# Row maxima of the global attention: carried by DMA through memory, kept in three banks, twelve steps ahead

### What is the reference?

```python
xn = _group_norm(x, gn_scale, gn_bias)
qkv = jnp.einsum('bhwc,cd->bhwd', xn, w_qkv)
qkv = qkv.reshape(B, H * W, N_HEADS, 3 * hd)
q, k, v = jnp.split(qkv, 3, axis=-1)
atten = jnp.einsum('bihd,bjhd->bijh', q, k) * scale
atten = jax.nn.softmax(atten, axis=2)
res = jnp.einsum('bijh,bjhd->bihd', atten, v)
```

### What was edited?

The identity, its copy, the four matmuls, their bank (`row_ps`) and the copy of the rows are gone. The columns of the maxima go into a 128x32 tile, VectorE turns it in blocks of 32x32, and the queue of SyncE stores the result in memory and reads it back into two rows of `q_hm` (`rows`); the constant row is set once. The freed bank becomes a third one for maxima. `EARLY` goes from 8 to 12, so the columns are made after step 3 of a block where it was step 7. In `attend` of TensorE the values of each half follow that half's scores and maxima.

```diff
-    EARLY = 8
-    COL_STEP, ROW_STEP, COPY_STEP = 7, 8, 9
+    EARLY = 12
+    COL_STEP = KP - EARLY - 1
+    MX = 3
...
     D_LOWS, P_LOWS = lows(KP - 1)
+    ITEMS = 2 * UNITS
+    WHOLE = ITEMS // MX * MX
+
+    def bank_of(i):
+
+        return i % MX if i < WHOLE else i - WHOLE
+
+    def items_read(i):
+
+        if i >= MX:
+            return i - MX + 1
+        last = max(x for x in range(ITEMS) if bank_of(x) == bank_of(i))
+        return last + 1 - ITEMS
...
-        max_cols = ph.sb("max_cols", [P, QT, P], F16)
+        max_cols = ph.sb("max_cols", [P, 32], F16)
+        max_rows = ph.sb("max_rows", [P, 32], F16)
...
-        mx = [ph.ps(f"mx{x}", [P, 512]) for x in range(2)]
+        mx = [ph.ps(f"mx{x}", [P, 512]) for x in range(MX)]
-        row_ps = ph.ps("row_ps", [P, GT])
...
-            sp.dma_start(idf[:, :], ident).then_inc(consts_in, 16)
+            def rows(mj):
+
+                u, q0 = mj // QB % 2, mj % QB * GT
+                sp.wait_ge(cols_ready, mj + 1)
+                sp.dma_start(row_max[mj % 2], max_rows[:, :]).then_inc(cols_out, 16)
+                sp.wait_ge(cols_out, 16 * (mj + 1))
+                for r in range(2):
+                    dst = q_hm[u][hd + r:hd + r + 1, q0:q0 + GT].rearrange("o (t b p) -> o t b p", t=QT, p=32)
+                    src = row_max[mj % 2].rearrange("(b o t) p -> o t b p", b=P // 32, t=QT)[r:r + 1]
+                    sp.dma_start(dst, src).then_inc(rows_in, 16)
+
             for n in range(2):
                 load(n, n)
-            for n in range(HEADS):
-                u = n % 2
-                b, h = n // heads, n % heads
+            sp.wait_ge(consts, CONSTS)
+            rows(0)
+            for done in range(HEADS * QB + 1):
+                if done < HEADS * QB:
+                    rows(done + 1)
+                if done == 0 or done % PER_STORE:
+                    continue
+                n, part = (done - 1) // QB, (done - 1) % QB // PER_STORE
+                u, b, h = n % 2, n // heads, n % heads
                 img = out[b * S:(b + 1) * S, h * hd:(h + 1) * hd].rearrange("(t p) f -> p t f", p=P)
-                for part in range(STORES):
-                    tiles = slice(part * S // P // STORES, (part + 1) * S // P // STORES)
-                    sp.wait_ge(block_out, QB * n + (part + 1) * QB // STORES + FREE)
-                    sp.dma_start(img[:, tiles, :], o_head[u][:, tiles, :]).then_inc(head_stored[u], 16)
-
-                if n + 2 <= HEADS:
+                tiles = slice(part * PER_STORE * QT, (part + 1) * PER_STORE * QT)
+                sp.wait_ge(block_out, done + FREE)
+                sp.dma_start(img[:, tiles, :], o_head[u][:, tiles, :]).then_inc(head_stored[u], 16)
+
+                if done % QB == 0 and n + 2 <= HEADS:
                     load(n + 2, u)
...
             def max_half(base, k, x, u, q0):
 
                 tq, c = k // KC, k % KC
-                if not (isinstance(base, int) and base + k < 1):
-                    pe.wait_ge(mx_read, 2 * (base + k) + x - 1)
-                pe.matmul(mx[x][:, :], q_hl[u][:, bass.ds(q0 + tq * P, P)],
+                i = 2 * k + x
+                if not (isinstance(base, int) and 2 * base + items_read(i) <= 0):
+                    pe.wait_ge(mx_read, 2 * base + items_read(i))
+                pe.matmul(mx[bank_of(i)][:, :], q_hl[u][:, bass.ds(q0 + tq * P, P)],
                           k_hh[u][:, (2 * c + x) * 512:(2 * c + x + 1) * 512],
                           start=True, stop=True).then_inc(mx_ready, 1)
-
-            def max_rows(mj):
-                pe.wait_ge(cols_ready, mj + 1)
-                for tq in range(QT):
-                    last = pe.matmul(row_ps[:, tq * P:(tq + 1) * P], max_cols[:, tq, :], id16[:, :],
-                                     start=(tq == 0), stop=(tq == QT - 1), skip_group_check=True)
-                last.then_inc(rows_ready, 1)
...
-            def values(j, kp, u):
+            def values(j, kp, h, u):
                 d, p = lows(kp)
-                if by_dve(kp):
+                if h in by_dve(kp):
                     pe.wait_ge(low_dve, j * D_LOWS + d + LOW_START)
-                pe.wait_ge(low_pool, j * P_LOWS + p + LOW_START)
-                if kp == 0:
+                else:
+                    pe.wait_ge(low_pool, j * P_LOWS + p - (len(by_pool(kp)) - 1 - by_pool(kp).index(h)) + LOW_START)
+                if kp == 0 and h == 0:
                     pe.wait_ge(sums_out, j + FREE)
...
-                if kp == KP - 1:
+                kt, done = 2 * kp + h, kp == KP - 1 and h == 1
...
+                if done:
                     last.then_inc(block_done, 1)
...
                     else:
                         if kp + AHEAD == KP:
-                            pe.wait_ge(q_ready, j + 2)
+                            pe.wait_ge(rows_in, 32 * (j + 2))
                         next_scores = ((j + 1) * KP, kp + AHEAD - KP), ahead[0]
                     for h in range(2):
                         score_half(*next_scores[0], h, *next_scores[1])
                         max_half((j + n) * UNITS, k, h, *ahead[n - 1])
-                    values(j, kp, u)
-                    if kp == ROW_STEP:
-                        max_rows(j + 1)
+                        values(j, kp, h, u)
...
-            max_rows(0)
-            pe.wait_ge(q_ready, 1)
+            pe.wait_ge(rows_in, 32)
             pe.wait_ge(head_loaded[0], 16 * (LOADS - FIRST))
...
 
             def max_to_cols(mj, steps):
                 dve.wait_ge(mx_read, (mj + 1) * 2 * UNITS)
                 steps.link(dve.tensor_reduce(neg_max[:, :], part_max[:, :, :], AX.X, ALU.max, negate=True))
-                steps.link(dve.tensor_scalar(max_cols[:, :, hd], neg_max[:, :], 1.0 / STAT, None, ALU.mult))
-                dve.scalar_tensor_tensor(max_cols[:, :, hd + 1], neg_max[:, :], 1.0 / STAT, max_cols[:, :, hd],
-                                         ALU.mult, ALU.subtract).then_inc(cols_ready, 1)
-
-            def rows_to_q(mj, u, q0):
-                dve.wait_ge(rows_ready, mj + 1)
-                dve.tensor_copy(q_hm[u][hd:P, bass.ds(q0, GT)], row_ps[hd:P, :]).then_inc(q_ready, 1)
+                if not (isinstance(mj, int) and mj == 0):
+                    dve.wait_ge(cols_out, 16 * mj)
+                steps.link(dve.tensor_scalar(max_cols[:, 0:QT], neg_max[:, :], 1.0 / STAT, None, ALU.mult))
+                steps.link(dve.scalar_tensor_tensor(max_cols[:, QT:2 * QT], neg_max[:, :], 1.0 / STAT, max_cols[:, 0:QT],
+                                                    ALU.mult, ALU.subtract))
+                dve.transpose(max_rows[:, :], max_cols[:, :]).then_inc(cols_ready, 1)
...
                     reduce_half((j + n) * UNITS, k, 0)
@@ -810,8 +825,6 @@
                     else:
                         low(j + 1, 0)
                     reduce_half((j + n) * UNITS, k, 1)
-                    if kp == COPY_STEP:
-                        rows_to_q(j + 1, u_next, q_next)
                     if kp == COL_STEP:
                         max_to_cols(j + 1, steps)
...
 
             for u in range(2):
                 dve.memset(k_lc[u][hd:P, :], 0.0).then_inc(zeroed, 1)
-            dve.memset(max_cols[:, :, :], 0.0).then_inc(zeroed, 1)
+            dve.memset(max_cols[:, :], 0.0).then_inc(zeroed, 1)
             dve.wait_ge(zeroed, 3)
 
-            dve.memset(max_cols[:, :, hd + 2:hd + 3], shift).then_inc(consts, 1)
             for u in range(2):
+                dve.memset(q_hm[u][hd:P, :], shift).then_inc(consts, 1)
                 dve.memset(k_lc[u][hd:hd + 3, :], STAT).then_inc(consts, 1)
-            dve.wait_ge(consts, 4)
-            dve.sem_inc(consts, 1)
             for k in range(UNITS):
                 for x in range(2):
                     reduce_half(0, k, x)
             max_to_cols(0, Chain(dve, dve_steps, 0))
-            rows_to_q(0, 0, 0)
             for k in range(EARLY):
                 for x in range(2):
                     reduce_half(UNITS, k, x)
```

More of the change, by code:

```diff
@@ L498, in _, with global_attention_phase @@
             split(GROUPS - 1)
-def global_attention_phase(nc, name, qk, v, ident, out, heads, scale):
+def global_attention_phase(nc, name, qk, v, row_max, out, heads, scale):
     S = H * W
@@ L545, in global_attention_phase @@
     D_LOWS, P_LOWS = lows(KP - 1)
+    ITEMS = 2 * UNITS
[7 more added lines that the diff above has]
+        return last + 1 - ITEMS
     with Phase(nc, name) as ph:
-        idf = ph.sb("ident", [P, P])
-        id16 = ph.sb("ident16", [P, P], F16)
         q_hl = [ph.sb(f"q_hl{u}", [P, S], F16) for u in range(2)]
@@ L564, in global_attention_phase @@
         st = [ph.ps(f"st{k}", [P, 2, GT]) for k in range(ST)]
-        mx = [ph.ps(f"mx{x}", [P, 512]) for x in range(2)]
+        mx = [ph.ps(f"mx{x}", [P, 512]) for x in range(MX)]
         o_ps = ph.ps("o_ps", [P, 512])
-        row_ps = ph.ps("row_ps", [P, GT])
-        consts_in = ph.sem("consts_in")
         zeroed = ph.sem("zeroed")
```

(45 more changed lines are left out.)

### What does the profiler show before the change?

The page is one execution under the profiler, slowest core; times in us unless marked ns, Lnnn a source line. Parts: engine busy times, 40 slices in busy tenths (PEclk is TensorE's granted clock), DMA queues, the critical chain, the costliest instruction groups (busy, mean ns, idle before and its releaser), DMA issues. The chain is left out here.

```text
span 5199.5 us, 135422 instructions
## 1 busy us (share of the span) xinstructions
PE 4538.5 (87%) x49113; PEld 2950.6 (57%) x49113; DVE 3860.0 (74%) x7312; ACT 3768.8 (72%) x5816; POOL 2448.8 (47%) x3042
## 2 busy tenths in 40 slices
PE   6799979996765788879767999999999999999997
PEld 4466646663533466656543566656665666566666
DVE  7799976663226789834356888888888888888883
ACT  5699954441216989956434799989998999899992
POOL 4433323330003634333145566666666666666664
PEclk9999989998777899989878899999999999999999
DMA  5666522116265567522267101010101010010106
GB/s 168 180 135 139 114 72 61 54 47 175 60 185 161 178 144 150 106 86 84 89 198 218 30 4 38 4 36 4 38 4 38 4 35 7 15 25 5 37 5 200
DMA packets 561524, 433.35 MB, mean 83 GB/s; under 512 B 226587, under 2 KB 542109, under 8 KB 549533
## 3 DMA queue, kind: packets, MB, share of 16 engines
q1 hardware_dynamic: 550173, 411.97, 30.8%
q10 hardware_dynamic: 11008, 16.78, 0.9%
HBM read 268.91 MB, written 159.74 MB: 82 GB/s over the span
## 5 line engine op out<-in xcount | busy, mean ns | idle before, releaser
L639 POOL TENSOR_TENSOR ga_p_lo<-ga_p,ga_p_hi 128x512 f16<-128x512 f32 x1281 | 1459.6, 1156 | 803.9 <-DVE ga_p_lo L800 745.5
L781 DVE TENSOR_REDUCE ga_part_max<-ga_mx 128x1 f32<-128x512 f32 x2096 | 1377.8, 686 | 173.0 <-PE ga_mx L655 162.6
L750 ACT ACTIVATE ga_p<-ga_st 128x1024 f32<-128x1024 f32 x1027 | 1051.0, 1023 | 245.2 <-PE ga_st L673 185.0
L753 ACT ACTIVATE ga_p_hi<-ga_st 128x1024 f16<-128x1024 f32 x1026 | 1045.6, 1019 | 0.7 <-issue 0.7
L655 PE MATMUL ga_mx<-ga_k_hh,ga_q_hl 128*128 128x512 f16 x2096 | 809.4, 386 | 66.9 <-DVE ga_part_max L781 43.1
L691 PE MATMUL ga_o_ps<-ga_v,ga_p_hi 128*128 128x65 f16 x8192 | 859.3, 193 | 6.9 <-issue 4.0
L693 PE MATMUL ga_o_ps<-ga_v,ga_p_hi 128*128 128x64 f16 x8192 | 861.3, 195 | 0.0
L695 PE MATMUL ga_o_ps<-ga_v,ga_p_lo 128*128 128x65 f16 x8192 | 856.7, 192 | 0.0
L691 PEld LDWEIGHTS ga_o_ps<-ga_v,ga_p_hi 128*128 128x128 f16 x8192 | 761.4, 96 | 97.5 <-issue 15.3
L693 PEld LDWEIGHTS ga_o_ps<-ga_v,ga_p_hi 128*128 128x128 f16 x8192 | 760.4, 97 | 58.6 <-issue 6.1
L671 PE MATMUL ga_st<-ga_q_hl,ga_k_hh 128*128 (+1 forms) x2054 | 781.8, 381 | 11.5 <-issue 10.4
(11 more groups left out here) (236 smaller groups left out, 8615.3 us busy)
## 6 DMA issues: line engine op xcount, KB each, us to landing
qk_local<-f_qks SPq DMA_DIRECT2D x128, 256.0 KB, 2.7
l_q<-qk_local SPq DMA_DIRECT2D x128, 256.0 KB, 5.1
l_k<-qk_local SPq DMA_DIRECT2D x128, 256.0 KB, 7.8
v_local<-f_vs SPq DMA_DIRECT2D x32, 520.0 KB, 3.6
att_local<-l_o SPq DMA_DIRECT2D x64, 256.0 KB
t_a<-att_local SPq DMA_DIRECT2D x32, 512.0 KB
x<-t_y SPq DMA_DIRECT2D x128, 128.0 KB
f_x<-x SPq DMA_DIRECT2D x32, 512.0 KB, 4.4
```

The costliest lines, as they stand in the source:

```text
L639: pool.tensor_tensor(p_lo[kp % RING][:, h, :], p32[kp % RING][:, h, :], p_hi[kp % RING][:, h, :], ALU.subtract).then_inc(low_pool, 1)
L750: act.activation(p32[kp % RING][:, :, :], st[kp % ST][:, :, :], ACT.Exp, scale=exp_scale)
L753: act.activation(p_hi[kp % RING][:, :, :], st[kp % ST][:, :, :], ACT.Exp, scale=exp_scale).then_inc(exp_done, 1)
L781: dve.tensor_reduce(part_max[:, k // KC, part:part + 1], mx[x][:, :], AX.X, ALU.max).then_inc(mx_read, 1)
```

### How fast was the old version?

| | us |
|---|---|
| median of 3 timed runs (5188.77 to 5206.85) | 5199.66 |
| the profiled execution's own time | 5201.37 |
| its span in the trace | 5199.5 |
| TensorE busy, of the span | 4538.5 (87%) |
| VectorE busy | 3860.0 (74%) |
| ScalarE busy | 3768.8 (72%) |
| GpSimd busy | 2448.8 (47%) |
| one block, from one copy of its sums to the next (4028.58 to 4062.82) | 34.24 |
| one step on TensorE without waits (scores at 3999.92 to those at 4001.95) | 2.03 |
| one of the 2096 reductions of maxima on VectorE, line 781 | 0.686 |
| TensorE's weight loads for maxima idle until such a reduction ended, in all | 358.8 |
| a store of results, from issue to landing (median) | 2.3 |

### Faster or slower?

New time over old: 1.0027, so close to no change.

The kernel became slightly slower: 5212.55 us median of 20 runs (5200.21 to 5225.11) against 5199.09 us for the kernel before in the same comparison, a ratio of 1.0027 with a 95% interval of 1.002 to 1.0035, so 13.5 us. The profiled execution has a span of 5209.6 us.

The account below looks back on a forecast made before the run. The prediction took a loop of VectorE and GpSimd subtractions to bound the global attention, not TensorE or ScalarE. It added 17 us in the blocks and 13 at the start, 30 us slower, and forecast 5228 us, range 5190 to 5254.

Parts of the forecast that it names:

- VectorE's and GpSimd's subtractions set the pace: Global attention, 64 blocks: each engine's subtraction lets the other's next start, 8.11 us for four steps, with no room left.
- taking them away brought nothing: In the blocks: four matmuls leave TensorE, not the limit, and the rows' copy leaves a 4.19 us distance where it was free.
- the columns would cost 0.27 us more a block: Between two VectorE subtractions after step 3: a link and a transpose lengthen 0.78 us to about 1.05, 17 us over 64 blocks.
- the start would cost 13 us: Before the loop: eight more reductions, 5.5 us, and the first rows' wait behind the loads plus two trips, some 8 us.
- eight more reductions: On VectorE before the loop: eight more reductions at 686 ns each, 5.5 us.
- the forecast's 8: Before the loop: the first rows wait behind the loads, then make two trips of about 2.3 us, some 8 us.
- lets TensorE run ahead of a VectorE that is still just as late: Third bank for maxima: TensorE gets ahead but VectorE is no earlier, so no time was counted for it.
- the 30 forecast: Whole kernel: sum of the added costs, 17 us in the blocks and 13 us at the start.
- The rival named in the prediction: TensorE's two-bank waits are the limit; three banks save 112 us against 13 at the start, about 5101 us; faster: 0.15.

### Why was the prediction right on the direction and wrong on the size?

The main cause of the outcome: in the blocks the change took work from places that had room (four matmuls from TensorE, a copy on VectorE that ran while VectorE would have waited for GpSimd) and added work where there was none, a link and a transpose on VectorE between two subtractions that GpSimd and VectorE hand to each other. With the transpose and its link left out of the blocks (the first block's rows then serve all), and everything else of the change kept, the kernel took 5200.1 us, ratio 1.0001 to the kernel before, and a block 34.21 us, the length before the change (34.22), in place of 34.41. With all column work left out of the blocks it took 5154.8 us. The rest of the loss, 10.1 us up to the first block's copy of its sums, lies ahead of the loop, and the third bank gave part of the loss back.

- That VectorE's and GpSimd's subtractions set the pace was right. Two subtractions of VectorE start 2.91 us apart where the columns stand between them and 1.95 where nothing does; with the columns left out, blocks shrank by 0.91 us, nearly those 0.96, and with two banks in place of three, the 56 blocks in which no loop turns kept their length (1916.3 against 1916.7 us in sum). Without the matmuls and the copy of the rows, and with the transpose out too, a block was as long as before: taking them away brought nothing, as forecast.
- That the columns would cost 0.27 us more a block, 17 us, was too much: they grew from 0.78 to 1.00 us and blocks by 0.19, which is about 12 us over 64 blocks (an estimate). In the 56 blocks without a turn 9.2 us were measured, since the seven right behind a turn became 0.5 us shorter in sum.
- That the start would cost 13 us (eight more reductions, then the rows' wait behind the loads and two trips through memory) was near, 11.1 us, but in part by luck. Eight more reductions cost 3.8 us (5.5 forecast). The two fills on VectorE, 3.47 us each, which the forecast had not counted, delayed the first maxima by 8.1 us, and the loads, which it had counted, were over before the rows were stored. With the fills moved to GpSimd the maxima started 8.5 us earlier, the rows did wait for the loads, and from the first maxima's end to the next ones it took 9.9 us more than before the change (18.25 against 8.34), near the forecast's 8; the whole stretch got only 0.8 us shorter. The third bank took 3.0 us off the first maxima, which was not counted either.
- The step that failed is that the third bank "lets TensorE run ahead of a VectorE that is still just as late", priced at nothing. In ordinary blocks that was so. But it is worth something where TensorE is the late one: ahead of the loop, at the low clock (granted 0.50, so 1.2 of 2.4 GHz), the 32 first maxima took 19.23 us in place of 22.19, and the seven blocks in which a loop turns (at the outer loop's turn TensorE stops for over 3 us) took 6.7 us less in all. With two banks put back alone, the maxima took 22.19 us again, the three outer turns 120.0 us in place of 113.5, the four inner ones 141.6 in place of 138.3, and the kernel 5231.7 us, ratio 1.0071 to the kernel before. From the first fill to the last copy of sums the bank is worth 15.1 us: 5.7 ahead of the first copy, 9.8 at the turns. Without it that stretch is 27.8 us longer than before the change (15.8 up to the first copy, 8.8 in the 56 blocks, 3.2 at the turns), near the 30 forecast: the bank is most of the miss, and the columns' smaller price stands against a dearer start. Whether the first maxima would gain from it at the full clock no run shows.

So 30 us were summed up (the forecast of 5228 us names 28 to 29) and 13.5 measured: the start 11.1 where 13 were forecast, the columns about 9 where it was 17, and at the turns 6.7 us less where nothing was forecast. (The trace's own sum is 12.6 us, since the first block, up to its copy, took 1 us less.) The rival named in the prediction, that TensorE's waits for the two banks were the limit (5101 us), fell: with two banks put back ordinary blocks kept their length.

### What carries over to other kernels?

Before taking work off an engine, look at what stands between the two operations that hand the pace to each other: work there is paid nearly in full (0.91 of 0.96 us here), work in a stretch where the engine would wait is free, and the same copy can be one or the other by its step. An idle gap on one engine is room only if the operation moved into it does not have to wait for what the other engine is doing just then: the columns, moved into such a gap after step 2, took 1.83 us in place of 1.00. A further buffer that does nothing in the steady state can still pay at starts and turns of loops, so price those by themselves.

### What did the runs show of the hardware?

With the columns after step 2, a small operation of VectorE on two inputs in SBUF, the memory on the chip (128x4), took 1.07 us while GpSimd ran its subtraction, and ended with it (4040.75 and 4040.74); with GpSimd idle it took 0.16 us. In the kernel after the operation ahead of it, one input and a constant, took a median of 403 ns in the blocks and 172 ns ahead of the loop: it ended at 4046.49, and GpSimd's subtraction, in this row of its timeline, at 4046.48. It was so before the change too (414 against 177 ns), so this wait is no part of what the change cost.

```profile
4045.32 1.16 POOL L666 TENSOR_TENSOR ga_p_lo<-ga_p,ga_p_hi 128x512 f16<-128x512 f32 x1 [0.81 <-DVE ga_p_lo L815]
```

In the kernel after the operation on one input ended 23 to 27 ns behind GpSimd's subtraction in each of the 64 blocks, and with the columns after step 2 the operation on two inputs ended 16 to 20 ns behind it in all 61 blocks in which the two met. The reduction of 128x32 took the same with and without GpSimd at work (186 to 189 ns); the 32x32 transpose (211 ns) never met a subtraction of GpSimd, so these runs do not tell whether it would wait. By the Trainium skill, "SBUF — State Buffer", section "SBUF: two separate sides", VectorE and GpSimd share one pair of ports, which the first to start holds for its whole instruction, against operations of VectorE with two SBUF inputs or in a two-port mode; the traces here agree, with the 1.07 us and the ends beside them. Read so, the record of an operation holds its wait for the port, and the profile calls it busy. The ends are the evidence; no run here changed the ports alone.

TensorE stopped at every turn of the outer loop, for 3.29 to 3.53 us in the kernel before and 3.39 to 3.99 us in the kernel after, put down to issue; what it did in that time the trace does not show.
